# One-core conv, windowed attention and graph-gated experts: the last quarter of the dense work moved beside the gathers, keys counted in groups

## The diff under test

Convolution, attention and table become parts that can be placed side by side. First come six images of the convolution, 74 of the 112 strips, and the 128 token blocks of the nodes. Then one block holds the scatters and all row gathers on GpSimd, and on the other engines, in this order, the last two images, 38 strips, three chunks of scans, the remaining 68 token blocks, and the experts' matmuls with the other 13 chunks of scans; semaphores join the parts. The counting takes the last key of each group of 32 (64 columns in place of 2,048), at strip 2 of the attention; 128 indirect DMAs then gather the one group in which each node ends, and VectorE counts inside it beside the table. The scatters come ahead of the first gathers. In the attention one DMA per strip reads the values from a copy laid out by windows that the convolution writes (before: seven, of which one on GpSimd); all transfers of the attention are on the SyncE queue. The experts' outputs are computed channels first, and the finish transposes them on TensorE. Loops are written out.

```diff
+GROUPS_ALL = EDGES // GROUP
+HOT = 16
 AHEAD = 4
+EARLY = 6
+EARLY_STRIPS = 74
+ZEROS = 2048
+SCANS_FIRST = 3
+EXPS_AFTER = tuple(4 * (c - 3) for c in range(15)) + (49,)
 STATE = 2 * GHEADS + GH
...
 FOLD_AT, TURN_AT, PROJECT_AT = 0, 3, 13
-SORT_FIRST = 44
+SORT_FIRST = 20
 
 SPANS = [(0, 128, 0), (128, JT, NODES)]
...
+def conv_part(nc, block, lasting, keep, io, image0, N, prologue, t1_dram, q_dram, kpad_dram, vpad_dram, vwin_dram, sorted_dram, b_dram, over=None):
...
+            def widen(n):
+                last = n * TILES + TILES - 1
+                for g in range(last - 2, last + 1):
+                    sp.wait_ge(qkv_stored[g % 3], 64 * (g // 3 + 1))
+                rows = vpad_dram[image0 + n]
+                for kx in range(WIN):
+                    sp.dma_start(vwin_dram[image0 + n, :, kx],
+                                 bass.AP(rows.tensor, rows.offset + kx * C, [[PW * C, PH], [QCOLS * C, BLOCKS], [1, C]])).then_inc(widened, 16)
+
...
+            if over is not None:
+                sp.sem_inc(over, 1)
...
+def attention_part(nc, block, lasting, io, lo, hi, t1_dram, q_dram, kpad_dram, vwin_dram, t2_dram, index=None, begin=None, over=None):
...
+            if begin is not None:
+                sp.wait_ge(begin, 1)
...
+            def load_val(st):
+                n, s = of(st)
+                wait(sp, pv_ready, 2 * st.i - 6)
+                sp.dma_start(val[st.at][:], v_rows[n, s * QROWS * WIN:s * QROWS * WIN + KEYS]).then_inc(v_loaded[st.at], 16)
...
+                weigh_values(st)
+                if index is not None and i == index.COUNT_AT:
+                    pe.wait_ge(t2a_done, i)
+                    index.count(pe)
...
+    def digits(self, dve):
+        done = self.link = Link(dve, self.done_sem)
+        lasts = self.dst[:].rearrange("p (g k) -> p g k", k=GROUP)[:, :, GROUP - 1]
+        dve.wait_ge(self.key_in, 64)
+        dve.tensor_copy(self.psI, self.iota[:]).then_inc(self.iota_set, 1)
+        done(dve.tensor_scalar(self.dst[:], self.key[:], SRC_BITS, NODES - 1, ALU.logical_shift_right, ALU.bitwise_and))
+        done(dve.tensor_scalar(self.group[:], lasts, 127, None, ALU.bitwise_and))
+        done(dve.tensor_copy(self.digit[:, 0, :], self.group[:]))
+        done(dve.tensor_scalar(self.group[:], lasts, 7, None, ALU.logical_shift_right))
+        done(dve.tensor_copy(self.digit[:, 1, :], self.group[:]))
+        dve.wait_ge(self.iota_set, 1)
+        for g in range(self.COLS // HOT):
+            for d in range(2):
+                m = dve.tensor_tensor(self.hot[d][:, g * HOT:(g + 1) * HOT, :], self.psI.unsqueeze(1).to_broadcast([128, HOT, 128]),
+                                      self.digit[:, d, g * HOT:(g + 1) * HOT].unsqueeze(2).to_broadcast([128, HOT, 128]), ALU.is_equal)
+        m.then_inc(self.hot_ready, 1)
...
+    def count(self, pe):
+        pe.wait_ge(self.hot_ready, 1)
+        for c in range(self.COLS):
+            m = pe.matmul(self.psC, self.hot[1][:, c, :], self.hot[0][:, c, :], start=c == 0, stop=c == self.COLS - 1)
+        m.then_inc(self.counted, 1)
+        pe.wait_ge(self.totals, 1)
+        pe.matmul(self.psB, self.before[:], self.base[:], start=True, stop=True).then_inc(self.based, 1)
+        pe.wait_ge(self.grouped, 1)
...
+    def gather_keys(self, pool):
+        rows = self.key_dram.rearrange("p (g k) -> (p g) k", k=GROUP).bitcast(I32)
+        pool.wait_ge(self.grouped, 1)
+        for t in range(128):
+            pool.indirect_dma_start(out=self.keys[:, t, :], out_offset=None, in_=rows,
+                                    in_offset=bass.IndirectOffsetOnAxis(ap=self.group_ix[:, t:t + 1], axis=0)).then_inc(self.keys_in, 16)
+        pool.wait_ge(self.keys_in, 16 * 128)
...
+    def gathers(self, pool, table_dram, adst_dram, b_dram):
+        keep = self.keep
+        pool.indirect_dma_start(out=keep.b_first[:], out_offset=None, in_=adst_dram,
+                                in_offset=bass.IndirectOffsetOnAxis(ap=keep.first_ix[:, 0:1], axis=0)).then_inc(self.b_gathered, 16)
+        for t in range(128):
+            pool.indirect_dma_start(out=b_dram, out_offset=bass.IndirectOffsetOnAxis(ap=keep.posi[:, 1, t:t + 1], axis=0),
+                                    in_=keep.node_dst[:, t, :], in_offset=None,
+                                    bounds_check=EDGES - 1, oob_is_err=False).then_inc(self.b_placed, 16)
+        for c in range(NFC):
+            s = c % AHEAD
+            pool.wait_ge(self.edge_in[s], (c // AHEAD + 1) * 16)
+            for f in range(FC):
+                pool.indirect_dma_start(out=self.row[s][:, f, :], out_offset=None, in_=table_dram[0:NODES],
+                                        in_offset=bass.IndirectOffsetOnAxis(ap=keep.edge[s][:, 0, f:f + 1].bitcast(I32), axis=0)
+                                        ).then_inc(self.rows_in[s], 16)
+
...
+        sp.wait_ge(self.scanned, c + 1)
+        sp.dma_start(state_view[c], self.state[c % 2][:]).then_inc(self.state_out[c % 2], 16)
+        if c + AHEAD < NFC:
+            sp.dma_start(self.keep.edge[c % AHEAD][:], edge_dram[c + AHEAD]).then_inc(self.edge_in[c % AHEAD], 16)
+        if c + 2 < NFC:
+            sp.dma_start(self.bsrc[c % 2][:], b_view[c + 2]).then_inc(self.b_in[c % 2], 16)
...
+                for e in range(EXPERTS):
+                    pe.matmul(psH[e][:], w1[:, e, :], z[par][:], start=True, stop=True).then_inc(hid_ready, 1)
+                wait(pe, y_done[par], k)
+                for e in range(EXPERTS):
+                    pe.wait_ge(gelu_done, t * EXPERTS + e + 1)
+                    m = pe.matmul(psY[par][:, e // 2, :], w2[:, e, :], hid[e][:], start=e % 2 == 0, stop=e % 2 == 1)
+                    if e % 2 == 1:
+                        m.then_inc(y_ready, 1)
 
 
...
+            conv_weights, keep = ConvWeights(nc, whole), Keep(nc, whole)
+            edge_in = [soft(f"e_edge_in{i}") for i in range(AHEAD)]
+
+            with ExitStack() as ctx:
+                stage = Semaphores(nc, ctx)
+                with nc.Block() as block:
+                    conv_part(nc, block, stage, conv_weights, io, 0, EARLY, True, t1, q, kpad, vpad, vwin, ordered, b)
+                clear(nc, stage.all)
+
+            with ExitStack() as ctx:
+                stage = Semaphores(nc, ctx)
+                index = Index(nc, ctx, stage, soft, keep, io, ordered, edge_rows, node, first, ends)
+                with nc.Block() as block:
+                    attention_part(nc, block, stage, io, 0, EARLY_STRIPS, t1, q, kpad, vwin, t2, index=index)
+                with nc.Block() as block:
+                    table_part(nc, block, stage, conv_weights, keep, io, 0, NODES // 128, True, t2, z, table, adst, index=index, edge_in=edge_in)
+                clear(nc, stage.all)
+
+            with ExitStack() as ctx:
+                stage = Semaphores(nc, ctx)
+                edge = Edge(nc, ctx, stage, soft, keep)
+                edge.edge_in = edge_in
+                conv_over, attention_over, table_over = stage("conv_over"), stage("attention_over"), stage("table_over")
+                with nc.Block() as block:
+                    @block.gpsimd
+                    def _(pool):
+                        edge.gathers(pool, table, adst, b)
+
+                    conv_part(nc, block, stage, conv_weights, io, EARLY, IMAGES - EARLY, False, t1, q, kpad, vpad, vwin, ordered, b, over=conv_over)
+                    attention_part(nc, block, stage, io, EARLY_STRIPS, IMAGES * STRIPS, t1, q, kpad, vwin, t2, begin=conv_over, over=attention_over)
+                    edge.tiles(nc, ctx)
+
+                    @block.sync
+                    def _(sp):
+                        sp.wait_ge(attention_over, 1)
+                        edge.open(sp, b)
+                        for c in range(SCANS_FIRST):
+                            edge.out(sp, c, b, edge_rows, state)
+
+                    @block.vector
+                    def _(dve):
+                        dve.wait_ge(attention_over, 1)
+                        edge.start(dve)
+                        for c in range(SCANS_FIRST):
+                            edge.scans(dve, c)
+
+                    @block.scalar
+                    def _(act):
+                        act.wait_ge(attention_over, 1)
+                        for c in range(SCANS_FIRST):
+                            edge.exps(act, c)
+
+                    @block.tensor
+                    def _(pe):
+                        pe.wait_ge(attention_over, 1)
+
+                    table_part(nc, block, stage, conv_weights, keep, io, NODES // 128, JT, False, t2, z, table, adst, over=table_over)
+                    ffn_part(nc, block, stage, edge, io, table_over, z, b, edge_rows, state, y)
+                clear(nc, stage.all)
+
+        finish_phase(nc, io, state, node, first, ends, table, adst, y, t2, out)
...
+                def turn(k):
+                    s, (lo, hi) = k % SLOTS, CHUNKS_AT[k]
+                    pe.wait_ge(y_in[s], loads(k))
```

(121 more changed lines are left out.)

2078 lines of the change are left out of this document (989 added, 1089 removed).

## What the kernel has to compute

```python
x = relu(sum_over_32_paths(relu(bn(conv1x1(relu(bn(conv3x3(relu(bn(conv1x1(x))))))))) + x)   # x: (8, 56, 56, 64)
t = tokens(x)                                     # 25,088 tokens of 64 channels
t = t + attention(layernorm(t))                   # 8 heads of 8 channels, 7x7 window, softmax, projection
# the graph-gated experts: 16,384 nodes, 262,144 edges, 4 heads x 4 experts
h = (ln_t @ W_gat).reshape(M, 4, 4)
e = leaky_relu(a_src[src] + a_dst[dst], 0.2)
alpha = exp(e - segment_max(e, dst)) / segment_sum(...)
scores = layernorm(segment_sum(h[src] * alpha)).mean(over heads)     # top 2 of 4 experts, softmax of their scores
t = t + sum_e gate_e * (gelu(ln_t @ W1[e] + b1[e]) @ W2[e] + b2[e])
```

## Baseline

| | |
|---|---|
| measured, median of 3 | 5,607.36 us (5,578.90 to 5,610.69) |
| span of the profiled execution | 6,624.5 us |
| busy: PE, DVE, ACT, POOL | 3,002.6, 3,002.1, 1,456.9, 2,970.5 us |
| POOL, row gathers (2,048) | 2,014.2 us busy, 989.2 us idle before them |
| mean granted TensorE clock | 0.628 of full speed |

### Profiler output for the unedited kernel

How to read it: one execution, slowest core, us unless ns; L and a number is a source line. 1 busy time by engine, 2 the same in 40 slices (tenths; PEclk the granted TensorE clock), 3 DMA queues, 4 the chain that set the end, 5 groups by cost and what they waited for, 6 DMA issues and landing times. The chain is left out here.

```text
span 6624.5 us, 60648 instructions
## 1 busy us (share of the span) xinstructions
PE 3002.6 (45%) x16592; PEld 2109.7 (32%) x16592; DVE 3002.1 (45%) x4301; ACT 1456.9 (22%) x5679; POOL 2970.5 (45%) x3274
## 2 busy tenths in 40 slices
PE   2888888869999760000444241311313130130620
PEld 1445455458888650000233120200202120120410
DVE  5888888649999731010899120110101011010358
ACT  0334343348888510000000010000000000010110
POOL 1000000026667537777000657575675757667045
PEclk9788888769999855555555555555555555555555
DMA  6566556646666450000000011110111111011143
GB/s 141 87 95 96 94 94 95 95 75 102 101 104 103 87 146 8 8 7 8 3 3 3 10 37 25 34 28 14 45 15 34 25 34 28 14 45 15 58 166 118
DMA packets 583690, 381.06 MB, mean 58 GB/s; under 512 B 404996, under 2 KB 524852, under 8 KB 577748
## 3 DMA queue, kind: packets, MB, share of 16 engines
q1 hardware_dynamic: 384376, 216.58, 14.6%
q10 hardware_dynamic: 89403, 109.89, 9.4%
q0 software_dynamic: 109728, 52.69, 6.7%
HBM read 232.80 MB, written 145.29 MB: 57 GB/s over the span
## 5 line engine op out<-in xcount | busy, mean ns | idle before, releaser
L1569 POOL DMA_INDIRECT e_row<-scratch_table,e_edge x2048 | 2014.2, 983 | 989.2 <-issue 680.8
L1750 PE MATMUL f_psY<-f_w,f_hid 128*128 128x64 f32 x1568 | 363.0, 425 | 1657.4 <-ACT f_hid L1701 1292.2
L1633 DVE TENSOR_TENSOR f_y<-f_psY,f_b 128x1024 f32<-128x1024 f32 x49 | 59.8, 1219 | 2298.5 <-DMA scratch_t<-t 1711.2
L1750 PEld LDWEIGHTS f_psY<-f_w,f_hid 128*128 128x128 f32 x1568 | 342.5, 330 | 1753.4 <-ACT f_hid L1701 1371.8
L1608 DVE TENSOR_TENSOR i_hot<-f_psH,i_digit 128x1024 bf16<-128x1024 f32 x512 | 582.3, 1211 | 640.0 <-DMA scratch_parts<-h2p 356.8
L1701 ACT ACTIVATE f_hid<-f_psH,f_b 128x512 f32<-128x512 f32 x196 | 131.4, 687 | 2933.9 <-PE f_psH L1745 1351.7
L1733 PE MATMUL f_psH<-i_hot 128*128 128x128 bf16 x2048 | 264.8, 310 | 958.3 <-DVE i_hot L1608 761.2
L964 POOL MEMSET a_wproj<- 128x128 f32 x1 | 0.2, 210 | 1367.4 <-POOLq L161 1367.4
L1077 ACT ACTIVATE prob<-psS,low 128x100 f32<-128x100 f32 x1568 | 514.1, 373 | 61.9 <-DVE low L1110 61.9
L1733 PEld LDWEIGHTS f_psH<-i_hot 128*128 128x128 bf16 x2048 | 197.3, 140 | 1025.7 <-DVE i_hot L1608 825.7
L472 PE MATMUL psH<-h,c_w 128*128 128x448 f32 x1008 | 511.5, 595 | 3.8 <-ACT h L584 2.0
(11 more groups left out here) (281 smaller groups left out, 5329.9 us busy)
## 6 DMA issues: line engine op xcount, KB each, us to landing
stack<-scratch_parts ACTq DMA_DIRECT2D x504, 112.0 KB
e_row<-scratch_table,e_edge POOLq DMA_INDIRECT x2048
scratch_y<-f_y ACTq DMA_DIRECT2D x49, 512.0 KB
scratch_state<-e_state SPq DMA_DIRECT2D x16, 1536.0 KB, 6.0
g_y<-scratch_y SPq DMA_DIRECT2D x24, 1024.0 KB
val<-scratch_vpad SPq DMA_DIRECT2D x672, 35.0 KB
scratch_parts<-h2p ACTq DMA_DIRECT2D x56, 336.0 KB, 3.3
keys<-scratch_kpad SPq DMA_DIRECT2D x112, 155.0 KB
```

The costliest lines, as they stand in the source:

```text
L1569: pool.indirect_dma_start(out=row[s][:, f, :], out_offset=None, in_=table_dram, in_offset=bass.IndirectOffsetOnAxis(ap=edge[s][:, 0, f:f + ...
L1750: m = pe.matmul(psY[par][:, j, e * C:(e + 1) * C], hid[e][:, j * 128:(j + 1) * 128], w2[:, e, :], start=True, stop=True)
```

## Expected

GpSimd, issuing scatters and row gathers one by one, bounds the last long stage. About 1,890 us ahead, 2,800 of DMAs, 30 contention and 340 for last scan and finish gave 5,060; predicted 5,080 us, range 4,720 to 5,330.

## Timing with the edit

The kernel now needs 7.4% less time.

| | before | after |
|---|---|---|
| measured, median | 5,602.75 us (5,578.90 to 5,610.69, 4 runs) | 5,187.62 us (5,183.48 to 5,198.26, 4 runs) |
| ratio to before | 1 | 0.9264 (95% interval 0.9243 to 0.9285) |
| span of the profiled execution | 6,624.5 us, again 5,612.1 us | 5,183.3 us |

A forecast was written before the change was run, and what follows sets the result against it.

The forecast's parts named there:

- the counting of keys really stood for 600 us ahead of the scatters: Edge stage before: VectorE's crawl is real, counting lasts about 1,110 us, a DMA takes 1.0 us; changed kernel 5,300 us.
- hidden beside 512 gathers: Edge stage before: unprofiled, counting runs freely beside 512 gathers (about 650 us), other 1,664 DMAs 1.3 us each; changed kernel 5,060.
- the crawl of VectorE in the first profile: One-hot counting: VectorE makes tiles 12% of the time beside gathers, 88% alone; if real, the changed kernel takes 5,300 us.
- The price of one DMA: GpSimd's scatters and gathers: 1.3 us each as in the profile, 976 ns plus issue; the alternative was 1.0 us.
- two images and 38 strips, 700 us, beside 830 us of DMAs: Late convolution and attention: their 700 us fit beside the first 641 DMAs, 830 us.
- 1,890 us ahead of the chain: Before GpSimd's DMAs: six images, 74 strips with counting and two thirds of the table, about 1,890 us.
- 2,800 for the chain: Scatters and gathers on GpSimd: 2,177 DMAs at 1.3 us each, 2,800 us.
- 30 for contention: GpSimd's DMAs beside the other engines' work: contention adds perhaps 30 us.
- 340 behind it: After the last gather: last scan and finish take 340 us.
- the convolution ahead of the chain, 1,058 us foreseen: First six images: 1,391 less 333 us, the 333 being two eighths of the convolution's 1,330.
- the 747 us named for strips, counting and table: Between early convolution and DMAs: 74 strips (870 less 283 us), about 35 for counting, two thirds of the table.
- The strongest way to slower: VectorE and ScalarE crawl beside all gathers, late dense work takes 1,300 us, chunks 200 not 166: about 5,900 us; slower 0.04.

## Looking back

### Why the prediction was right

Forecast 5,080 us, measured 5,187.62, inside the range of 4,720 to 5,330. The mechanism held; of the terms of the sum one was clearly mis-sized, and errors of opposite sign hid part of it.

**The main cause.** Both kernels end with one chain on GpSimd of 2,177 indirect DMAs, issued one after the other at 1.31 to 1.32 us each, and a tail of 300 us. The change does not shorten that chain (2,851 us before, 2,877 after); it starts it 449 us earlier, at 2,005.6 in place of 2,454.9 us, because two images, 38 strips and a third of the table no longer stand ahead of it. When that overlap alone was taken away, by letting GpSimd wait for the late dense work, the kernel took 5,926.88 us, 739 more.

**Counting was free already.** The prediction weighed whether the counting of keys really stood for 600 us ahead of the scatters, as the stretched profile showed it, or was hidden beside 512 gathers, and held the second for likelier. It was hidden: with seven eighths of the counting left out of the kernel before, it took 5,608.39 us, ratio 0.9994. So counting 32 times fewer keys brought no time where the counting stood. What it is for, by the order of the program, is to make places known before the table is finished, so that the scatters can come first and the chain moves as a whole; no run put the long counting into the new kernel. That the crawl of VectorE in the first profile might be real, which the prediction allowed for, has fallen: profiled again, the same kernel spans 5,612.1 us, and VectorE counts at 98% busy beside the gathers.

**The price of one DMA was right.** 1.3 us were taken from 976 ns busy plus the issue gap. Without 512 of the gathers the kernel took 4,634.83 us, and its remaining 1,536 ran at 1.29 us each.

**The dense work does fit beside the first DMAs.** The prediction laid two images and 38 strips, 700 us, beside 830 us of DMAs. They took about 785 us (2,005 to 2,790 us in the profile), and leaving all of them out shortens the kernel by 52 us only (5,135.31 us). Those 52 us are contention, against 30 foreseen: the row gathers take 1.321 us beside the dense work and 1.294 without it. The stretch arises beside the attention, 1.48 us a gather, and the scans right behind it, not beside the convolution (1.28), although the DMA engines are busier there (0.51 of the time, 0.46 beside the attention). A gather that meets VectorE's product of two tiles of SBUF (128 x 1400, 1.62 us, one a strip) ends 0.82 us after the product, and takes 1.84 us at the median in place of 0.94; in the trace that happened in 37 of the 38 late strips. The Trainium skill, page "GPSIMD Engine Reference", section "Key points", says that GpSimd shares its SBUF interfaces with VectorE and names instructions with two SBUF inputs among those that contend. The trace agrees: 37 of 38 such products lengthened a gather, and of 74 convolution steps with an input from PSUM one did.

**The terms of the sum.** The prediction added 1,890 us ahead of the chain, 2,800 for the chain, 30 for contention and 340 behind it: 5,060, and stated 5,080. The profile after has 2,006, 2,877 and 301: 116 and 47 us too little foreseen, 39 too much, 124 in all. Two of the sums do not close. 2,177 DMAs at 1.3 us are 2,830 us and not 2,800. And the parts named for the 1,890 add up to some 1,805 only: 1,058 for the convolution, 587 + 35 for 74 strips and counting, 125 for two thirds of the table. For the other 85 us no part is named, and by luck they covered a good third of the error that follows.

**Mis-sized: the convolution ahead of the chain, 1,058 us foreseen, 1,273 measured.** The prediction took off two eighths of its 1,330 us. Behind it the terms were good: the 747 us named for strips, counting and table were 733. Of the missing 215 us, 138 are the new copies of the values by windows, which the prediction did not price: without them the attention started 138 us earlier. The ten transfers of an image slowed the convolution's steps beside them (some 73 us in the six images), and the last image's copies stood alone at the end (some 65 us). They held SyncE 83 us an image, with the loads of x queued behind, but that alone is not it: issued from GpSimd they cost as much. Of the other 77 us the sort of the edge keys is the likeliest owner. It does not shrink with the images, yet a quarter of its cost was taken off. Its whole price in six images was 159 us: so much earlier the attention started when the sort was left out too. What it costs in eight images was not measured. By an estimate (448 steps at the 2.59 us that they take without sort, in place of 2.73, and a first step at 80 us in place of 147) it is 130 us there; three quarters of these, 98 us, were in the forecast, and some 60 were not.

**The copies and the queue they spare.** The copies cost the first part 138 us and buy one transfer per strip where there were ten, six on SyncE and four on GpSimd (the description of the kernel before says seven). Issuing them from GpSimd brought nothing (5,199.63 us): the share of time that the DMA engines were busy rose to 0.8, and the steps stayed slow. Leaving them out brought nothing either (5,195.00 us), because SyncE then issued 20 transfers a strip, without a pause, and the 74 strips took 138 us longer, 1.9 us each on top of 7.4. What paid was no copies and, besides, the loads of the attention's input t1 and the stores of its result t2 for the first 74 strips on GpSimd, which has only 128 key gathers to do there (dealt out two a strip): SyncE issued 16, a strip took 7.4 us again, and the kernel 5,052.75 us. The Trainium skill, page "DMA: Bandwidth & Descriptors", section "Specifications", gives 512 B as the smallest transfer for the full rate. The copies move 256 B pieces, and one of 217 KB held SyncE 6.2 us at the median; whether the size of the pieces is the reason no run here shows, since the ten transfers of a strip's values have 256 B pieces too, fewer of them, and held it 0.35 us each.

**The tail** took 301 us for gathers of sums, gates and output, where 340 had been allowed for it and the last scan.

The strongest way to slower was that VectorE and ScalarE crawl beside all gathers. It did not happen: the 38 late strips took some 310 us, fill and end included (2,478 to 2,790 us in the profile), where 283 had been reckoned, and GpSimd never waited for the gathers of chunk 4, which need chunk 0 scanned. The two late images took 473 us where 333 had been reckoned, but not because of the gathers: with GpSimd made to wait, the last strip came only 7 us sooner, and without the copies by windows the two images took 378 us. The room is small, though, 58 us: with a quarter of the gathers left out, GpSimd waited 149.9 us for chunk 4.

### What to carry to other kernels

Where one engine works through a long chain of fixed-price operations, count them, price one, and look for what stands ahead of the first. Work beside the chain is nearly free as long as it keeps ahead of what the chain needs from it, and cheaper preparation is worth nothing where it was hidden already. When work is moved forward or back by share (here two eighths of the images), price apart what does not scale with it, and price the helper transfers that make the move possible: they sat on the path. Add the named parts of a sum up once more: here they fell 85 us short of it. An average stretch of 2% can be one engine's instructions holding another's: look for the few long ones. A profiled span that lies far above the measured time should be taken again before its waits are read.

### What the runs showed of the hardware

- One indirect DMA on GpSimd that gathers 128 rows of 80 B takes 0.944 us busy at the median, one that scatters scores of 16 B to memory 0.982. Row gathers start 1.28 to 1.30 us apart where VectorE does little or accumulates from PSUM, and 1.48 us apart beside the attention.
- A gather that meets a product of two SBUF tiles on VectorE (128 x 1400, 1.62 us) does not end before it: in 37 of 38 strips the gather ended 0.81 to 0.83 us after the product, 1.84 us long at the median. Of 74 convolution steps that read PSUM and at most one tile of SBUF one lengthened a gather. The share of busy DMA engines was 0.51 beside the convolution and 0.46 beside the attention.
- An issue on SyncE is not always half a microsecond: the copies with 256 B pieces (217 KB each) held it for 6.2 us each at the median and 13.6 us at most, and the ten loads of one strip's values for 5.4 us together, while one load of the same values from the copy took 0.33 us.
- One profiled execution of the kernel before took 6,624.5 us where it takes 5,607 otherwise, with VectorE busy 12 of 100 us at the counting beside the gathers; in a second one it was busy 98%.
